# Image moments by matmul, a convolution that takes its high halves first, and border biases from nine fp32 matmuls

**Profile.** How to read it: one execution, slowest core, us unless ns; L and a number is a source line. 1 busy time by engine, 2 the same in 40 slices (tenths; PEclk the granted TensorE clock), 3 DMA queues, 4 the chain that set the end, 5 groups by cost and what they waited for, 6 DMA issues and landing times.

```text
span 238.9 us, 3431 instructions
## 1 busy us (share of the span) xinstructions
PE 200.8 (84%) x1321; PEld 126.7 (53%) x1321; DVE 188.7 (79%) x233; ACT 120.2 (50%) x229; POOL 125.6 (53%) x82
## 2 busy tenths in 40 slices
PE   0105889889999999999699991999998999999980
PEld 0004568568888888787244450444454445444450
DVE  1687978997299939999999969999859999138083
ACT  2436997521977549031998245532268323532240
POOL 0758999932800072000199962899940199991000
PEclk9999999999999999999799997699999999999997
DMA  7999500000023270000000969995766922447927
GB/s 192 222 245 216 116 3 0 0 3 11 4 102 110 23 179 3 0 3 0 0 1 3 209 120 237 233 199 106 102 142 154 197 54 47 90 100 201 248 67 187
DMA packets 13188, 24.68 MB, mean 103 GB/s; under 512 B 6754, under 2 KB 7796, under 8 KB 12148
## 3 DMA queue, kind: packets, MB, share of 16 engines
q1 hardware_dynamic: 9332, 19.51, 36.6%
q10 hardware_dynamic: 3840, 4.96, 9.1%
HBM read 6.11 MB, written 4.72 MB: 45 GB/s over the span
## 4 chain that ended last, share of the span: by engine, by line
PE 45%; DVE 22%; ACT 10%; POOL 7%; DMA 7%; issue 3%; ACTq 2%; SPq 2%; DVEq 0%
PE psum L926 23%; PE psum L985 17%; DVE psum L1147 12%; POOL kt L550 7%; DMA x_sb<-in_x_dram 4%; DVE xt_u L1168 3%; ACT cst L718 3%; ACT kt L771 3%; DMA kt<-kt 2%; PE psum L904 2%; DMA small<-small 1%; SPq L438 1%; ACTq L363 1%; DVE ht L1048 1%; DVE x_sb L1209 1%
## 5 line engine op out<-in xcount | busy, mean ns | idle before, releaser
L985 PE MATMUL psum<-xt_u,cv_t 128*128 128x470 f16 (+5 forms) x540 | 108.4, 365 | 8.6 <-DVE xt_u L1168 7.1
L985 PEld LDWEIGHTS psum<-xt_u,cv_t 128*128 128x128 f16 x540 | 53.6, 100 | 63.1 <-issue 8.7
L926 PE MATMUL psum<-kt,xt_u 128*128 128x280 f16 (+14 forms) x648 | 75.8, 273 | 3.5 <-POOL kt L550 3.4
L926 PEld LDWEIGHTS psum<-kt,xt_u 128*128 128x128 f16 x648 | 58.5, 98 | 18.7 <-POOL kt L550 3.9
L1147 DVE SCALAR_TENSOR_TENSOR psum<-xh_t,dwc,psum 128x768 f32<-128x768 f32 (+1 forms) x36 | 64.7, 1820 | 0.7
L771 ACT ACTIVATE kt<-psum,small 128x10 f32<-128x10 f32 (+7 forms) x84 | 30.2, 447 | 50.3 <-PE psum L985 43.3
L1147 DVE SCALAR_TENSOR_TENSOR acc<-xh_t,dwc,acc 128x768 f32<-128x768 f32 (+1 forms) x12 | 22.1, 1868 | 4.2 <-ACT acc L743 4.0
L703 ACT ACTIVATE r_sb<-psum,small 128x480 f32<-128x480 f32 (+1 forms) x20 | 12.0, 635 | 25.9 <-PE psum L926 25.9
L384 POOL TENSOR_TENSOR r_sb<-x_sb 128x1152 f32<-128x1152 f32 x2 | 6.1, 3058 | 27.9 <-DVE x_sb L1068 27.9
L1068 DVE SCALAR_TENSOR_TENSOR x_sb<-r_sb,x_sb 128x960 f32<-128x960 f32 (+1 forms) x8 | 14.0, 1771 | 5.0 <-ACT r_sb L703 5.0
L596 POOL TENSOR_TENSOR hp<-kt 128x1152 f32<-128x1152 f32 x3 | 9.0, 2993 | 13.9 <-DMA kt<-kt 13.9
(11 more groups left out here) (127 smaller groups left out, 211.6 us busy)
## 6 DMA issues: line engine op xcount, KB each, us to landing
ht<-hp SPq DMA_DIRECT2D x16, 288.0 KB, 5.5
kt<-kt ACTq DMA_DIRECT2D x12, 288.0 KB, 4.4
r_sb<-x_sb SPq DMA_DIRECT2D x12, 288.0 KB, 6.3
out_dram<-r_sb SPq DMA_DIRECT2D x12, 288.0 KB, 4.6
x_sb<-in_x_dram SPq DMA_DIRECT2D x4, 576.0 KB, 13.7
x_sb<-in_x_dram SPq DMA_DIRECT2D x4, 288.0 KB, 5.9
x_sb<-in_x_dram SPq DMA_DIRECT2D x4, 192.0 KB, 7.7
cvw<-in_L_conv_cv_w_dram SPq DMA_DIRECT2D x1, 576.0 KB, 16.5
```

What stands on the lines that cost most here:

```text
L926: last = pe.matmul(o[:, lo - r0:hi - r0, c0:c1], xt[:, xs, t % 2, n, :], src[:, lo - ROWS[a][0]:hi - ROWS[a][0], :], start=(first and (xs, ...
L985: last = pe.matmul(o[:, h0 - r0:h1 - r0, c0:c1], cv_t[:, ws, t, :], u[:, b % 2, us, h0 + dr:h1 + dr, c0 + dc:c1 + dc], start=(t == TAP_ORD ...
```

**Starting point.**

- median of 3 runs: 240.03 us
- the profiled execution: 240.69 us, span 238.9 us
- TensorE busy: 200.8 us (84%)
- VectorE busy: 188.7 us (79%)
- GpSimd busy: 125.6 us (53%)
- ScalarE busy: 120.2 us (50%)
- granted TensorE clock, mean: 0.972
- chain that ended last, TensorE: 45% of the span
- chain, VectorE / ScalarE / GpSimd / DMA: 22% / 10% / 7% / 7%

**Task.**

```python
def _L0_conv_ref(inp, sigma_x, sigma_y, opacity):   # Gaussian splat, patches of 48x48
    # kt[p]: the 21x21 Gaussian of pixel p, padded to 48x48, moved bilinearly to p's place
    ...
    out = jnp.einsum('bpc,phw->bchw', colors * opacity[None], kt)
    return unpatch(jnp.clip(out, 0.0, 1.0))

def _L1_conv_ref(x, dw_w, dw_b, pw_w, pw_b, cv_w, cv_b):
    ll, ch, cv, cd = _haar_dwt(x)
    t = jnp.stack([jnp.swapaxes(s, -1, -2) for s in (ll, ch, cv, cd)], axis=2).reshape(B, 4 * C, H // 2, W // 2)
    t = _conv2d(t, dw_w, dw_b, groups=4 * C, pad=1)
    t = _conv2d(t, pw_w, pw_b, groups=1, pad=0)
    t = _conv2d(t, cv_w, cv_b, groups=1, pad=1)
    t = jax.nn.gelu(t, approximate=False)
    ...
    return _haar_idwt(ll2, ch2, cv2, cd2)

x = x + _L0_conv_ref(_gn(x), sigma_x, sigma_y, opacity)
x = x + _L1_conv_ref(_gn(x), dw_w, dw_b, pw_w, pw_b, cv_w, cv_b)
```

**Patch.** First normalisation: a third of the first tile goes from GpSimd to ScalarE, and the mean columns are written after the kernels. Moments: `mom` is multiplied by a 0/1 matrix `spread` on TensorE in place of eight DMAs; the second pair's is inside the convolution of image 0. GpSimd's sums wait for all residual sums of x. The convolution takes the matmuls of a group in three passes, those with the pixels' low halves last, and waits for the low halves only ahead of these. Biases: nine fp32 matmuls with `cv_mid` stationary and nine moving columns each write `bank_all` directly; `pb_at` is now the table times the pointwise bias.

```diff
-            subbands(0)
-            moments(sp, 0)
+            subbands(0)
...
@@ GpSimd
-                out_, in_ = norm_tile(q, 0, *((0, HALF) if q else (2 * NORM, 3 * NORM)))
-                pool.tensor_scalar(out_, in_, scale, bias, ALU.mult, ALU.add).then_inc(xh_pool, 1)
+                    out_, in_ = norm_tile(q, 0, 0, HALF)
+                    pool.tensor_scalar(out_, in_, scale, bias, ALU.mult, ALU.add).then_inc(xh_pool, 1)
+
+            def mean_columns(q):
...
-                pool.wait_ge(x1_done, 2 * (t + 1))
+                pool.wait_ge(x1_done, 2 * TILES)
                 link(row_sums(pool, t, h0, h1))
...
             for n in range(CH):
                 kernel_lo(n)
+            mean_columns(0)
...
@@ the order of the first tiles
-        NEXT_TURNS = [{5: 0, 6: 1, 7: 2, 10: 3, 11: 4}, {12: 0, 13: 1, 14: 2, 16: 3, 17: 4},
+        NEXT_TURNS = [{8: 0, 9: 1, 10: 2, 12: 3, 13: 4}, {12: 0, 13: 1, 14: 2, 16: 3, 17: 4},
...
-        EXCHANGE = (1, 6)
+        EXCHANGE, MOMENTS, MOMENTS_IN = (1, 6), (2, 9), (0, 3)
-        HI_AFTER = {0: [(0, 0)], 1: [(0, 1)], 2: [(0, 2)], 4: [(0, 3)], 6: [(0, 4)],
+        HI_AFTER = {1: [(0, 0)], 2: [(0, 1)], 3: [(0, 2)], 4: [(0, 3)], 6: [(0, 4)],
...
-        RIGHT_AFTER = 6
+        RIGHT_AFTER = 9
...
@@ ScalarE
+                if n == 1:
+                    normalise_third()
...
-                if m == 0:
-                    act.activation(edge_w[0:KE, :], bank_edge, ACT.Copy)
...
             squares(3, 1)
-            moments(act, 1)
-            gelu_back(0, range(2, NG))
+            gelu_back(0, range(2, 3))
+            act.wait_ge(mom_done, 2)
+            act.activation(rmom, bank_mom[1], ACT.Copy).then_inc(mom_copied, 1)
+            gelu_back(0, range(3, NG - 1))
             depth_hi(1)
+            gelu_back(0, range(NG - 1, NG))
             tap0(2)
-            gelu_back(1, range(NG - 1))
+            gelu_back(1, range(NG - 2))
             depth_hi(2)
+            gelu_back(1, range(NG - 2, NG - 1))
             tap0(3)
...
@@ TensorE
+            def moments(q):
+
+                pe.wait_ge(sq_done, 2 * NG * (q + 1))
+                pe.wait_ge(x1_done, 4 * (q + 1))
+                pe.wait_ge(negm_done, q + 1)
+                pe.wait_ge(spread_done, PB)
+                if q == 0:
+                    pe.wait_ge(xt_lo_done, 3 * TB + 3)
+                for b in range(PB):
+                    last = pe.matmul(bank_mom[q][:, MOM * b:MOM * (b + 1)], spread[:, P * b:P * (b + 1)],
+                                     mom[:, MOM * q:MOM * (q + 1)], start=True, stop=True, skip_group_check=True)
+                last.then_inc(mom_done, 1)
...
                 for t in range(TAPS):
-                    pe.matmul(bank_edge, pb_at[:, EDGE_LO + TAPS - 1 - t:2 * EDGE_LO + 2 * TAPS - 1 - t],
-                              cv_mid[:, P * t:P * (t + 1)], start=(t == 0), stop=(t == TAPS - 1),
-                              skip_group_check=True)
+                    last = pe.matmul(bank_all, cv_mid[:, P * t:P * (t + 1)], pb_at[:, EDGE_W * t:EDGE_W * (t + 1)],
+                                     start=(t == 0), stop=(t == TAPS - 1), skip_group_check=True)
+                last.then_inc(all_done, 1)
...
-                    pe.wait_ge(u_lo_done, PARTS * b + NEED[g])
+                    pe.wait_ge(u_hi_done, PARTS * b + NEED[g])
                     if n >= 2:
                         pe.wait_ge(gelu_done, n - 1)
+                    if n == NG * MOMENTS_IN[0] + MOMENTS_IN[1] + 1:
+                        pe.wait_ge(mom_copied, 1)
...
-                        for ws, us in ((0, 0), (0, 1), (1, 0)):
+                    for ws, us in ((0, 0), (1, 0), (0, 1)):
+                        if us and (b, g) == MOMENTS_IN:
+                            pe.wait_ge(gelu_done, n)
+                            moments(1)
+                        if us:
+                            pe.wait_ge(u_lo_done, PARTS * b + NEED[g])
+                        for t in TAP_ORDER:
...
-            pe.wait_ge(edge_ready, 1)
-            pe.matmul(bank_all, edge_w[0:KE, :], edge[0:KE, 0:EDGE_W], start=True, stop=True,
-                      skip_group_check=True).then_inc(all_done, 1)
...
@@ VectorE
-                dve.tensor_copy(edge[:, 0:EDGE_W], edge_in).then_inc(edge_ready, 1)
+                dve.tensor_scalar(pb_at[:, :], edge_in, pws[:, P:P + 1], None, ALU.mult).then_inc(edge_ready, 1)
...
-                    if m == 0:
-                        dve.tensor_tensor(edge_w[EDGE_LO:KE, :], bank_edge[EDGE_LO:KE], edge_w[EDGE_LO:KE, :],
-                                          ALU.subtract)
...
@@ finish_depth
                     if g:
                         depth_lo(b, g - 1)
+                    if (b, g) == (1, 1):
+                        image_moments(1)
...
-            depthwise(1, 1, 6)
-            image_moments(1)
-            depthwise(1, 6)
+            depthwise(1)
             finish_depth(1)
```

More of the change, by code:

```diff
@@ L84, in profile_tables @@
     return [t.reshape(P, -1) for t in (arg, w0, w1)]
-EDGE_HI, EDGE_LO = 0, 32
-KE = EDGE_LO + TAPS
 EDGE_W = 9
 def edge_table():
-    t = np.zeros((P, EDGE_W), np.float32)
+    t = np.zeros((TAPS, EDGE_W), np.float32)
     for tap in range(TAPS):
         dr, dc = tap // 3 - 1, tap % 3 - 1
-        for place in range(9):
+        for place in range(EDGE_W):
             h, w = (0, 1, PATCH - 1)[place // 3] + dr, (0, 1, PATCH - 1)[place % 3] + dc
-            for row in (EDGE_HI + tap, EDGE_LO + tap):
-                t[row, place] = DS * (0 <= h < PATCH and 0 <= w < PATCH)
-    return t
+            t[tap, place] = DS * (0 <= h < PATCH and 0 <= w < PATCH)
+    return np.broadcast_to(t.reshape(1, -1), (P, TAPS * EDGE_W))
 def constants():
@@ L146, in splat_wavelet_kernel @@
         cvb = sb("cvb", [P, 1])
-        edge = sb("edge", [P, EDGE_W + 1], F16)
-        edge_w = sb("edge_w", [P, P], F16)
-        pb_at = sb("pb_at", [P, 2 * EDGE_LO + 2 * TAPS - 1])
+        pb_at = sb("pb_at", [P, TAPS * EDGE_W])
         cv_t = sb("cv_t", [P, 2, TAPS, P], F16)
-        small = sb("small", [P, 480])
+        small = sb("small", [P, 576])
         def view(names):
@@ L157, in view @@
                 at += n
-            assert at <= 480
+            assert at <= 576
             return views
         MOM = 2 * NG + 5
-        (gauss, inv2, opn, bn1, mv1, gn1, mom, gmom, rmom, gn2, sd, so, ro, s2, r2,
+        (gauss, inv2, opn, bn1, mv1, gn1, mom, spread, rmom, gn2, sd, so, ro, s2, r2,
          rsd, cscale, omax, omx, romx, espl, first_sum, first_negm, gbias) = view(
-            [3 * CH, 2 * CH, CH, 72, 4, 16, PAIRS * MOM, B * 2 * MOM, PB * MOM, 12 * PAIRS] + 13 * [1] + [9])
+            [3 * CH, 2 * CH, CH, 72, 4, 16, PAIRS * MOM, PB * P, PB * MOM, 12 * PAIRS] + 13 * [1] + [9])
         STATS = SP // 6
@@ L207, in splat_wavelet_kernel @@
         arow, pws = cst[:, AROW:AROW + P], cst[:, AROW + P:AROW + 2 * P + 1]
-        edge_in = cst[:, AROW + 2 * P + 1:AROW + 2 * P + 1 + EDGE_W]
-        assert AROW + 2 * P + 1 + EDGE_W <= at
+        edge_in = cst[:, AROW + 2 * P + 1:AROW + 2 * P + 1 + TAPS * EDGE_W]
+        assert AROW + 2 * P + 1 + TAPS * EDGE_W <= at
         mean_ll, mhalf = (cst[:, at + n:at + n + 1] for n in range(2))
@@ L232, in splat_wavelet_kernel @@
         bank_gy = bank_tr[2]
-        bank_edge, bank_all = bank_tr[0][0:KE, P:2 * P], bank_tr[0][:, 2 * P:2 * P + EDGE_W]
+        bank_mom = [bank_tr[2][:, 0:PB * MOM], bank_out[0][:, GR * PATCH:GR * PATCH + PB * MOM]]
+        bank_all = bank_tr[0][:, 2 * P:2 * P + EDGE_W]
         scratch = nc.dram_tensor("scratch", [2, P], F32, kind="Internal").ap()
@@ L250, in splat_wavelet_kernel @@
         var1, scale1, xh_pool, xh_act = sem("var1"), sem("scale1"), sem("xh_pool"), sem("xh_act")
-        xh_dve = sem("xh_dve")
+        xh_dve, xh_third = sem("xh_dve"), sem("xh_third")
         prod_done, kt_hi_done, kt_lo_done = sem("prod_done"), sem("kt_hi_done"), sem("kt_lo_done")
@@ L258, in splat_wavelet_kernel @@
         ht_in = [sem(f"subbands_in{b}") for b in range(B)]
-        mom_in = [sem(f"mom_in{q}") for q in range(PAIRS)]
+        mom_done, mom_copied, spread_done = sem("mom_done"), sem("mom_copied"), sem("spread_done")
         negm_done = sem("negm_done")
@@ L353, in splat_wavelet_kernel @@
         ROW_PARTS = [(range(0, 2), 0, SPLAT_GROUPS[1][1]), (range(2, NG), SPLAT_GROUPS[2][0], PATCH)]
[L355 to L365, removed]
         def norm_subbands(b, t):
@@ L494, in _ @@
             sp.wait_ge(gx_done, 1)
-            sp.dma_start(edge_in, const[:, CONST_W + P:CONST_W + P + EDGE_W]).then_inc(edge_row, 16)
+            sp.dma_start(edge_in, const[:, CONST_W + P:CONST_W + P + TAPS * EDGE_W]).then_inc(edge_row, 16)
             sp.wait_ge(sd_out, 1)
@@ L533, in normalise @@
                 rstd, scale, bias = (gn1[:, 8 * q + n:8 * q + n + 1] for n in range(3))
-                mean, var, negm = (gn1[:, 8 * q + n:8 * q + n + 1] for n in (3, 4, 7))
```

(56 more changed lines are left out.)

**Effect.** Slower: a run takes 2.1% more time than it did.

The changed kernel took 245.62 us (median of 6 runs, 242.94 to 246.03) beside 240.03 us for the kernel before; ratio 1.0209, 95% interval 1.0175 to 1.0242. The whole interval lies above 1, so it is slower, by some 2% or 5.6 us; 240.6 us was forecast.

What follows compares the result with a forecast made beforehand. Bound: GpSimd's low halves, then TensorE to 113.5 us, then the convolution with its stall moved to image 2. 240.0 - 0.5 - 0.3 (start) + 2.3 (clock) - 0.9 (subbands) = 240.6 us; range 237.9 to 242.2.

Steps and rivals of the forecast that it cites:

- the order of one GELU: ScalarE, second half: GELU of group 3 of image 1 stands behind image 2's high halves; TensorE needs its bank; start near 177 us.
- The start: Before the convolution: moving a third of the first normalisation to ScalarE and the mean columns behind the kernels saves 0.3 us.
- the bias and moments' matmuls: TensorE before the convolution: bias matmuls 0.5 us less, moments' matmuls 0.3 back; net 0.5 us earlier, the normalisation's 0.3 included.
- such an overlap in the second half: VectorE's last residual, 3.98 us, loses about 2.4 us as GpSimd no longer runs beside the residuals.
- the 5.22 us stall: TensorE's wait ahead of image 1's convolution goes, as that convolution needs only high halves to begin.
- one of 5 to 7 us: The stall moves by one image, to ahead of image 2's convolution, which starts near 177 us as before.
- The sum of the second half: Convolution part of the forecast: 2.3 us added for the clock, 0.9 taken off for the subbands.
- a guess of 0.9 for the subbands: Second half: fewer transfers in the way of the subbands save 0.9 us, a guess.
- the clock falls once more: TensorE's granted clock falls again, now behind the moved stall ahead of image 2, costing about 2.3 us.
- The biases: Nine bias matmuls keep 18 records, with wide weights and nine moving columns; 0.5 us less than the old 2.09 us.

**Why the prediction was wrong.**

The main cause of the miss is the new start, and in it the late turns of tile 1 (the transposes of the right patches' pixels, which TensorE makes between the splat's matmuls). With the old start put back the kernel took 239.3 us against 245.6; with the new start alone in the kernel before, 244.9 against 240.0 to 240.2. With only the turns put back it took 240.65, with only the third of the normalisation (and the mean columns) 243.9: 5.0 and 1.8 us, beside 6.3 for both. A second cost of nearly the same size, the order of one GELU, was forecast in kind: with it alone put back the kernel took 240.9 us.

- **The start was put at 0.3 us earlier, 0.5 with the bias and moments' matmuls: the step that failed.** It foresaw that GpSimd, with less to do, would wait for ScalarE's high halves, and said nothing of the later turns. Measured, the splat's matmuls end at 118.10 us against 113.51. The terms: 1.42 us because the kernels are finished later; 0.6 because GpSimd's first half of tile 2 comes later still; 2.31 of waiting for low halves; 0.44 for the moments' matmuls, where 0.3 was forecast; about 0.24 given back at the weights. They add to 4.5 of the 4.6. The sum also takes the 0.3 off twice, once inside the 0.5 and once by itself.
- **Why the kernels are later.** 1.8 us of work was taken from GpSimd, which began its first subtraction at 19.32 us. It then waited 2.01, 0.49, 0.64 and 0.38 us for the high halves of the next kernels, where before it had waited 0.36 once: the work taken from it came back as waiting, and 1.4 us more. At the second kernel it was still no later than before (22.40 against 22.54). Two things stood ahead of the high halves: the third itself on ScalarE, 1.01 us, and VectorE's own third, which took 1.56 us beside GpSimd's subtraction in place of 0.68. With the third back on GpSimd the kernels reached TensorE at 48.88 us, with the third on ScalarE and the old turns at 50.19; which of the two things weighs more is open.
- **Why 2.31 us more.** VectorE's last low halves of tile 1 came at 47.93 us in place of 42.97, behind turns that TensorE makes later. The small operation behind them took 2.34 us in place of 0.40, until GpSimd's last two subtractions were over, and the statistics of the second pair began at 51.10 instead of 44.19. GpSimd's column sums hang on these and fell on top of VectorE's: 2.45 and 2.56 us on VectorE in place of 0.66 and 0.65. TensorE waited for the low halves queued behind. Neither the order of VectorE's queue nor this overlap was looked at in the prediction, which reckoned with just such an overlap in the second half (3.98 us for a residual beside GpSimd's sums, rightly forecast to shrink by 2.4: it took 1.55).
- **That the 5.22 us stall ahead of image 1's convolution goes, and one of 5 to 7 us comes ahead of image 2: right.** It is 0.90 and 5.69 us. ScalarE writes image 2's high halves ahead of the GELU of group 3 of image 1, and that GELU held the PSUM bank that TensorE needed, as forecast; with that order put back the kernel gained 4.7 us, and 3.5 on top of the old start.
- **The sum of the second half: mis-sized, in the helpful direction.** It added 2.3 us for the clock and took off a guess of 0.9 for the subbands, 1.4 us in all. Measured, the stretch from the splat's end to the last matmul of the convolution shrank by 0.9 us, from 117.1 to 116.2. The guess was near (the subbands of image 2 came 33.5 us behind the splat's end in place of 34.5), but image 2's convolution began 62.1 us behind the splat's end in place of 64.0 (180.25 us, against 177.5 as the prediction itself counted it for the kernel before), and two waits of 0.69 and 0.29 us behind it went. So 2.3 us of the start's error were hidden; in the medians, too, the kernel with the old start stood 0.9 us below the one before (239.3 against 240.2).
- **That the clock falls once more and costs 2.3 us: right in kind.** The granted clock was 0.79 and 0.64 in the two stretches of 6 us at that wait. The 270 matmuls behind it took 54.02 us; at the pace of 26.09 us for 135 they would take 52.2, so 1.8 us.
- **The biases, 0.5 us less: mis-sized.** The stretch to the next group fell from 2.09 to 1.97 us, 0.12, by the traces alone. In these records nine moving columns were hardly faster than 128.
- **What the range left out.** Its upper end, 242.2 us, had no term for a later splat. The traces account for 3.7 us up to the last matmul of the convolution, the medians differ by 5.6; the other 1.9 lie in executions without a trace. One trace of a kernel with the same first half shows what may lie there: behind the wait near 73 us the granted clock fell to 0.86 and 0.85, and the splat ended 2.0 us later still, at 120.06. Lower mean clocks in the longest executions (0.973 to 0.976 against 0.981) fit that, but it was seen in one trace of four with that wait.

Apart from the start and the one order of the GELU, the change is a gain: with both put back it took 235.8 us, ratio 0.9837 to the kernel before (0.9802 to 0.9872).

**What to carry to other kernels.**

When a piece of work is postponed, follow every queue that waits for it to the next thing that queue owes somebody: here five groups of transposes, moved by a few chunks, made VectorE 5 us late for statistics, and behind these its own work and GpSimd's sums fell together. Work taken off an engine is worth its duration only if that engine's next input is there earlier too: 1.8 us taken from GpSimd, in good part put on the ScalarE that it then waited for, came back as 3.2 us of waiting. Where a high-priority piece is put ahead of another in an engine's order, ask who is waiting for the one behind: the GELU that ScalarE put second held the bank TensorE needed, and the order alone was worth 3.5 to 4.7 us.

**What the runs showed of the hardware.**

VectorE and GpSimd hold each other up. VectorE's sum of two 480-element inputs took 0.66 us alone and GpSimd's sum of two 1152-element inputs 2.10; side by side VectorE's two took 2.45 and 2.56 us, GpSimd's 2.50 and 2.52, and each of VectorE's ended 0.52 us behind GpSimd's. By the Trainium skill (SBUF — State Buffer, Who interferes with whom), the pair of SBUF ports that the two share is an exclusive lock, and a VectorE instruction with two SBUF inputs contends with a GpSimd instruction that reads SBUF; the trace agrees for the sums. An operation on ten elements took 0.40 us in the kernel before, 1.15 in one kernel, and 2.34, 2.36 and 2.42 in three others; in all five it ended within 0.12 us behind the end of one of GpSimd's subtractions, and in the last three it sat through the end of one and the whole of the next. So its time says where in GpSimd's chain it fell, not what it had to do.

The length of a wait did not by itself say what the clock would do. Waits of 2.31, 2.31 and 2.34 us near 73 us left the granted clock at 1.00 in three kernels, and 2.28 us brought 0.86 and 0.85 in a fourth. Waits of 1.70 and 1.90 us in the convolution left it at 1.00. Every one of 5.68 or 5.69 us brought it down, to between 0.50 and 0.72 in the lowest stretch of 6 us.
